# Layer 3's edge part as one program for each engine, with source logits from one-hot products and a softmax on chip

**Profile.** The page is one execution under the profiler, slowest core; times in us unless marked ns, Lnnn a source line. Parts: engine busy times, 40 slices in busy tenths (PEclk is TensorE's granted clock), DMA queues, the critical chain, the costliest instruction groups (busy, mean ns, idle before and its releaser), DMA issues. The chain is left out here.

```text
span 2598.8 us, 37930 instructions
## 1 busy us (share of the span) xinstructions
PE 1983.8 (76%) x7862; PEld 1193.3 (46%) x7875; DVE 1422.1 (55%) x3379; ACT 831.3 (32%) x2050; POOL 848.5 (33%) x862
## 2 busy tenths in 40 slices
PE   5580089696698798985669999999998498545593
PEld 2230023153354444442258888888887254323251
DVE  5765467365200466861257777777776474231464
ACT  0210034200210102641157777777776000201000
POOL 0287065174000464620033333333331000047471
PEclk9795589798799899997879999999999699765796
DMA  1110466275200575623144444444442570010471
GB/s 52 59 40 8 105 199 170 57 201 169 102 0 5 160 214 147 199 70 130 45 146 141 141 139 139 139 139 139 139 140 84 182 220 19 33 24 7 119 204 54
DMA packets 137101, 290.94 MB, mean 112 GB/s; under 512 B 43594, under 2 KB 51375, under 8 KB 136396
## 3 DMA queue, kind: packets, MB, share of 16 engines
q0 software_dynamic: 60352, 183.84, 26.0%
q1 hardware_dynamic: 73644, 102.70, 11.9%
q10 hardware_dynamic: 3040, 3.65, 0.5%
HBM read 249.82 MB, written 40.20 MB: 112 GB/s over the span
## 5 line engine op out<-in xcount | busy, mean ns | idle before, releaser
L1004 PE MATMUL psum<-gb,oh 128*128 128x512 f32 x504 | 282.2, 651 | 0.0
L709 POOL DMA_INDIRECT gb<-d_ts,srcI x168 | 160.9, 958 | 344.7 <-ACTq L1179 251.3
L1512 ACT ACTIVATE units<-psum,bkvc,gkvc 128x128 f32<-128x128 f32 x672 | 239.5, 445 | 1.0 <-PE psum L1466 1.0
L1415 POOL DMA_INDIRECT qg<-d_tq,dstI x84 | 79.3, 944 | 361.0 <-DVE lg L1572 359.8
L709 POOL DMA_INDIRECT sg<-d_tes,srcI x84 | 79.2, 943 | 345.3 <-POOLq L221 320.0
L981 DVE TENSOR_TENSOR gb<-gb,wt 128x512 f32<-128x512 f32 x252 | 172.4, 684 | 0.1
L1283 PE MATMUL psum<-msgs,marks 128*128 128x512 f32 x336 | 167.5, 623 | 3.6 <-DVE msgs L1244 2.6
L979 DVE TENSOR_SCALAR oh<-lane,dloc 128x128 f32<-128x128 f32 x252 | 73.9, 293 | 154.2 <-PE psum L1004 102.5
L1422 POOL DMA_INDIRECT ea<-in_edge_attr,idI x84 | 79.1, 942 | 230.4 <-POOLq L1354 185.4
L1001 PEld LDWEIGHTS psum<-wt,oh 128*128 128x128 f32 x504 | 93.9, 196 | 117.7 <-issue 116.6
L1504 ACT ACTIVATE hid<-hid,nb,rs 128x512 f32<-128x512 f32 x168 | 128.0, 809 | 53.1 <-DVE nb L1551 53.1
(11 more groups left out here) (318 smaller groups left out, 4338.6 us busy)
## 6 DMA issues: line engine op xcount, KB each, us to landing
d_vd<-vout SPq DMA_DIRECT2D x84, 256.0 KB, 3.5
gb<-d_vd SPq DMA_DIRECT2D x21, 1024.0 KB, 5.5
W<-in_L_gnn_W SPq DMA_DIRECT2D x2, 4096.0 KB, 19.7
spread<-d_dlocd SPq DMA_DIRECT2D x6, 896.0 KB, 5.9
h3r<-d_h3d SPq DMA_DIRECT2D x84, 64.0 KB, 3.4
Wqkv<-in_L_gnn_Wqkv SPq DMA_DIRECT2D x1, 3072.0 KB
d_h3d<-h SPq DMA_DIRECT2D x21, 128.0 KB, 2.3
gb<-d_ts,srcI POOLq DMA_INDIRECT x168, 3.8
```

What stands on the lines that cost most here:

```text
L709: g.indirect_dma_start(buf[:, u, :], None, table[:, :], bass.IndirectOffsetOnAxis(ap=index[:, t:t + 1], axis=0)).then_inc(got[k][u], 16)
L1004: pe.matmul(e.acc[:, bass.ds(blk * D, D)], e.oh[:, u, :], e.gb2[:, u, :], start=False, stop=True, skip_group_check=True).then_inc(used, 1)
L1512: i = a.activation(e.units[:, (4 * k + c) * P:(4 * k + c + 1) * P], e.ps[3 + k][:, c * P:(c + 1) * P], ACT.Relu, scale=e.gkvc[:, 4 * k + c ...
```

**Old kernel.**

| what | before |
|---|---|
| time of the profiled execution | 2600.55 us |
| its span | 2598.8 us |
| TensorE busy, share of the span | 1983.8 us, 76% |
| VectorE busy | 1422.1 us, 55% |
| GpSimd busy | 848.5 us, 33% |
| block that turns W3, first to last operation | 2261.83 to 2266.2 us |
| granted clock in the logits stage, 2308 to 2408 us | 0.50 |
| granted clock from 2408 to 2440 us | 0.58 |
| granted clock in the sums, 2440 to 2555 us | 0.96 |
| data moved in the sums, 2470 to 2500 us | 203 GB/s, DMA engines 71% busy |
| 128 x 512 product of VectorE from PSUM (times `asrc`) | 692 ns |
| one of the two passes of a message tile's product, at full clock | 0.43 us |

**Task.**

```python
h = (x @ W.T).reshape(n, h_, d_)
src, dst = (edge_index[0], edge_index[1])
h_src = h[src]
e_src = jnp.einsum('ehd,hd->eh', h_src, a_src)
e_dst = jnp.einsum('ehd,hd->eh', h[dst], a_dst)
e = jax.nn.leaky_relu(e_src + e_dst, NEG_SLOPE)
e = e * (1.0 + et_emb[edge_type])
e = e * edge_weight[:, None]
e_max = jnp.zeros((n, h_), x.dtype).at[dst].max(e)
e = jnp.exp(e - e_max[dst])
e_sum = jnp.zeros((n, h_), x.dtype).at[dst].add(e)
alpha = e / (e_sum[dst] + 1e-10)
msg = h_src * alpha[:, :, None]
out = jnp.zeros((n, h_, d_), x.dtype).at[dst].add(msg).reshape(n, h_ * d_)
```

**Change tried.** The source logits are no longer gathered. The source's number is split into lane and block; both are broadcast from DRAM over the partitions, and a one-hot of the lane times the table (in three bf16 parts for 5 blocks and 8 heads, 120 columns) gives 120 candidates for each edge, from which a mask by block and a 0/1 matrix `pick` take the 8 wanted. The destination's logits are made in the same way. The logits stay in SBUF; the softmax turns them by TensorE into rows of 128 slots for 84 tiles and runs its scans there. Logits, softmax and sums are one block with one list for each engine, unrolled, so GpSimd begins to fetch message rows (28 tiles are held) at the start of it. The weights go into the sums as high and low f32r parts, 16 columns. The block that turns W3 also makes the digits, the masks and the scans' penalties. The scratch buffers are laid out anew. `divide_parts` adds the two parts before dividing. The core of the diff, with blank lines left out (`segment_rows` supplies `near_sync`, `near_vector` and `near_tensor`: three loads of shifted destinations, two comparisons of 84 x 128, one product for whole rows, and copies of the penalties for 8 heads):

```diff
--- before.py
+++ after.py
+class SegmentSoftmax:
...
+    def tensor(self, pe):
+        e, H = self.e, self.H
+        for h in range(H):
+            i = pe.transpose(self.A[:, h * P:(h + 1) * P], e.lgA[:, h, :], e.ident[:, :])
+        i.then_inc(self.rows, 1)
+        pe.wait_ge(self.edges, 2)
+        pe.transpose(self.ends_ps[0:64, 0:NT], e.ends[0:NT, :], e.ident[0:NT, 0:NT]).then_inc(self.turned, 1)
+        pe.wait_ge(self.carried, 2)
+        pe.transpose(self.ends_ps[0:NT, P:P + 64], e.carry[0:64, 1:1 + NT], e.ident[0:64, 0:64]).then_inc(self.turned, 1)
+    def weights_back(self, pe):
+        e = self.e
+        pe.wait_ge(self.exped, 1)
+        for k, (first, n) in enumerate(self.groups):
+            for h in range(n):
+                i = pe.transpose(self.back_ps[k][:, h * NT:(h + 1) * NT], e.segF[0:NT, first + h, :], e.ident[0:NT, 0:NT])
+            i.then_inc(self.back, 1)
+    def scalar(self, a):
+        e, H = self.e, self.H
+        a.wait_ge(self.edges, 2)
+        a.activation(e.segA[0:NT, :, :].rearrange("p h l -> p (h l)"), self.A, ACT.Copy).then_inc(self.copied, 1)
+        a.wait_ge(self.centred, 1)
+        a.activation(e.segF[0:NT, :, :], e.segB[0:NT, :, :], ACT.Exp, scale=-1.0).then_inc(self.exped, 1)
+        for k, (first, n) in enumerate(self.groups):
+            a.wait_ge(self.back, k + 1)
+            a.activation(e.wt[:, first:first + n, :], self.back_ps[k][:, 0:n * NT].rearrange("p (h t) -> p h t", h=n),
+                         ACT.Copy).then_inc(self.laid, 1)
+            a.activation(e.wparts[:, :, 0, first:first + n], self.back_ps[k][:, 0:n * NT].rearrange("p (h t) -> p t h", h=n),
+                         ACT.Copy).then_inc(self.laid, 1)
+    def vector(self, v):
+        e, H = self.e, self.H
+        st = Steps(v, self.steps)
+        A3 = self.A.rearrange("p (h l) -> p h l", h=H)
+        F, B = e.segF[0:NT, :, :], e.segB[0:NT, :, :]
+        def flat(t):
+            return t.rearrange("p h l -> p (h l)")
+        penF, penB = (flat(e.rowpen[0:NT, k, 0:H, :]) for k in range(2))
+        v.wait_ge(self.rows, 1)
+        st(v.tensor_tensor_scan(flat(F), penF, self.A, -BIG, ALU.add, ALU.max))
+        st(v.tensor_tensor_scan(flat(B)[:, ::-1], penB[:, ::-1], self.A[:, ::-1], -BIG, ALU.add, ALU.max))
+        st.settle()
+        v.tensor_copy(e.ends[0:NT, 0:H], F[:, :, P - 1]).then_inc(self.edges, 1)
+        v.tensor_copy(e.ends[0:NT, 32:32 + H], B[:, :, 0]).then_inc(self.edges, 1)
+        v.wait_ge(self.turned, 1)
+        v.tensor_tensor_scan(e.carry[0:H, 2:2 + NT], e.wholes[0:H, :], self.ends_ps[0:H, 0:NT], -BIG,
+                             ALU.add, ALU.max).then_inc(self.carried, 1)
+        v.tensor_tensor_scan(e.carry[32:32 + H, 0:NT][:, ::-1], e.wholes[32:32 + H, :][:, ::-1],
+                             self.ends_ps[32:32 + H, 0:NT][:, ::-1], -BIG, ALU.add, ALU.max).then_inc(self.carried, 1)
+        v.wait_ge(self.copied, 1)
+        v.wait_ge(self.turned, 2)
+        for k, lane in ((0, 0), (1, P - 1)):
+            st(v.scalar_tensor_tensor(out=A3[:, :, lane], in0=self.ends_ps[0:NT, P + 32 * k:P + 32 * k + H],
+                                      scalar=e.joins[0:NT, k:k + 1], in1=e.segA[0:NT, :, lane], op0=ALU.add, op1=ALU.max))
+        st.settle()
+        st(v.tensor_tensor_scan(flat(F), penF, self.A, -BIG, ALU.add, ALU.max))
+        st.settle()
+        st(v.tensor_tensor_scan(flat(B)[:, ::-1], penB[:, ::-1], flat(F)[:, ::-1], -BIG, ALU.add, ALU.max))
+        st.settle()
+        if self.floor_zero:
+            v.scalar_tensor_tensor(out=B, in0=B, scalar=0.0, in1=e.segA[0:NT, :, :], op0=ALU.max,
+                                   op1=ALU.subtract).then_inc(self.centred, 1)
+        else:
+            v.tensor_tensor(B, B, e.segA[0:NT, :, :], ALU.subtract).then_inc(self.centred, 1)
+    def low_parts(self, v):
+        e, H = self.e, self.H
+        v.wait_ge(self.laid, 2 * len(self.groups))
+        v.tensor_tensor(e.wparts[:, :, 1, 0:H], e.wt[:, 0:H, :].rearrange("p h t -> p t h"), e.wparts[:, :, 0, 0:H],
+                        ALU.subtract).then_inc(self.parted, 1)
...
+class WeightedSums:
...
+    def gpsimd(self, g, first, last):
+        e = self.e
+        for t in range(first, last):
+            if t >= self.slots:
+                g.wait_ge(self.msg, t + 1 - self.slots)
+            g.indirect_dma_start(e.held[:, t % self.slots, :], None, self.table[:, :],
+                                 bass.IndirectOffsetOnAxis(ap=e.srcI[:, t:t + 1], axis=0)
+                                 ).then_inc(self.got[t % self.slots // U], 16)
+    def marks(self, v, it):
+        e, k = self.e, it % self.MARK_TURNS * U
+        if it >= NI:
+            return
+        if it >= self.MARK_TURNS:
+            v.wait_ge(self.used, (it - self.MARK_TURNS + 1) * U)
+        v.tensor_tensor(e.oh[:, k:k + U, :], e.lane[:, None, :].to_broadcast([P, U, P]),
+                        e.dloc[:, it * U:(it + 1) * U, None].to_broadcast([P, U, P]), ALU.is_equal).then_inc(self.marked, 1)
+    def vector(self, v):
+        e, H = self.e, self.H
+        for it in range(NI):
+            turn_slot = it % (self.slots // U)
+            v.wait_ge(self.got[turn_slot], (it // (self.slots // U) + 1) * 16 * U)
+            for u in range(U):
+                t = it * U + u
+                if t >= U:
+                    v.wait_ge(self.used, t + 1 - U)
+                v.tensor_tensor(e.gb2[:, u, :].rearrange("p (h d) -> p h d", h=H),
+                                e.held[:, t % self.slots, :].rearrange("p (h d) -> p h d", h=H),
+                                e.wt[:, 0:H, t:t + 1].to_broadcast([P, H, D // H]), ALU.mult).then_inc(self.msg, 1)
+                if u == 1:
+                    self.marks(v, it + 2)
+    def clear(self, pe):
+        e = self.e
+        for k in (6, 0, 1, 2, 3, 4):
+            pe.matmul(e.ps[k][:, :], e.zeros[:, 0:P], e.zeros[:, :], start=True, stop=True)
+    def tensor(self, pe, parted):
+        e, H = self.e, self.H
+        pe.wait_ge(parted, 1)
+        for it in range(NI):
+            for u, blk in enumerate(node_blocks(e, it * U, U)):
+                t = it * U + u
+                mark = e.oh[:, it % self.MARK_TURNS * U + u, :]
+                pe.wait_ge(self.marked, it + 1)
+                pe.matmul(e.ps[6][:, bass.ds(blk * 32, 2 * H)], mark,
+                          e.wparts[:, t, :, 0:H].rearrange("p k h -> p (k h)"), start=False, stop=True, skip_group_check=True)
+                pe.wait_ge(self.msg, t + 1)
+                pe.matmul(e.acc[:, bass.ds(blk * D, D)], mark.bitcast(F32), e.gb2[:, u, :], start=False, stop=True,
+                          skip_group_check=True).then_inc(self.used, 1)
...
+class SourceLogits:
...
+    def sync(self, sp):
+        e, C = self.e, self.RING * U * P
+        for c in range(NI // self.RING):
+            if c >= 2:
+                sp.wait_ge(self.kept, (c - 1) * self.RING)
+            for k in range(2):
+                sp.dma_start(e.spread2[:, c % 2, k, :], e.srcd[k:k + 1, c * C:(c + 1) * C].to_broadcast([P, C])
+                             ).then_inc(self.spread[c % 2], 16)
+    def of_turn(self, it):
+        at = it % self.RING * (U * P)
+        return self.e.spread2[:, it // self.RING % 2, :, at:at + U * P]
+    def vector(self, v):
+        e, H = self.e, 8
+        def marks(it):
+            c = it // self.RING
+            v.wait_ge(self.spread[c % 2], (c // 2 + 1) * 32)
+            if it >= 2:
+                v.wait_ge(self.src, it - 1)
+            v.tensor_scalar(e.ohS[:, it % 2, :], self.of_turn(it)[:, 0, :], e.laneP[:, 0:1], None,
+                            ALU.is_equal).then_inc(self.marked, 1)
+        def keep(it):
+            v.wait_ge(self.src, it + 1)
+            if it >= 2:
+                v.wait_ge(self.added, it - 1)
+            v.scalar_tensor_tensor(out=e.keptS[0:120, it % 2, :], in0=self.of_turn(it)[0:120, 1, :], scalar=e.blkP[0:120, 0:1],
+                                   in1=e.ps[it % 2][0:120, :], op0=ALU.is_equal, op1=ALU.mult).then_inc(self.kept, 1)
+        def finish(it):
+            ps = e.ps[4 + it % 2][:, 0:U * H]
+            v.wait_ge(self.added, it + 1)
+            if it >= 2:
+                v.wait_ge(self.done, it - 1)
+            v.tensor_scalar(e.lg3[:, it % 2, :], ps, 0.2, None, ALU.mult).then_inc(self.leaked, 1)
+            v.wait_ge(self.leaked, 2 * it + 1)
+            v.tensor_tensor(e.lg3[:, it % 2, :], e.lg3[:, it % 2, :], ps, ALU.max).then_inc(self.leaked, 1)
+            v.wait_ge(self.leaked, 2 * it + 2)
+            v.tensor_tensor(e.lgA[:, :, it * U:(it + 1) * U], e.lg3[:, it % 2, :].rearrange("p (u h) -> p h u", u=U),
+                            e.fac[:, it * U:(it + 1) * U, :].rearrange("p u h -> p h u"), ALU.mult).then_inc(self.done, 1)
+        marks(0)
+        for it in range(NI):
+            if it + 1 < NI:
+                marks(it + 1)
+            keep(it)
+            if it >= 1:
```

(207 more changed lines are left out.)

146 lines of the change are left out of this document (100 added, 46 removed).

**Forecast.** One chain of stages was taken to set the end: logits minus 53, softmax minus 5, sums minus 21, preparation plus 8, store about minus 1, in sum minus 72 us, giving 2530 us, between 2500 and 2560.

**After the run.** New time over old: 0.964, so faster.

The changed kernel takes 2508.62 us (median of 4 runs, 2505.14 to 2513.35) against 2602.91 us: ratio 0.964, 95% interval 0.962 to 0.966, or 94.3 us less. The profiled execution has a span of 2509.1 us, 89.7 us less than before. Its granted clock is 0.877 over the whole span, before it was 0.869.

A forecast was written before the change was run, and what follows sets the result against it.

The forecast's parts named there:

- The logits: Logits stage, gathers out of its path: 2.3 us a turn, 48 us for 100.6, minus 53.
- The softmax: Between logits and sums: DRAM trips go, longer scans, transposes and PSUM clearing come; 27 us for 32, minus 5.
- The scans: In the softmax: scans of 1024 for 672, 2.4 us for 1.56, worked out by length.
- the clearing of PSUM: Counted in the softmax's 27 us, as a cost paid at a low clock.
- The sums: Message sums, TensorE staying the limit: 4.6 us a turn, 97 us for 118, minus 21.
- Preparation and store: New preparation in the block that turns W3, mostly on VectorE, plus 8 us; merged store saves about 1.
- The fetch of rows during the logits: Message rows called no limit: 56 left at 1.26 us are 71 us.
- The way to the other side: One-hot turns cost 6 us, sums gain nothing, preparation and clearing add 15: 2630 us; slower given 0.04.

**Why the forecast held, and which of its terms missed.**

The forecast was 2530 us, 72 us less than before; 2508.62 us were measured, 94.3 us less, inside the range that was given and 21 us below its middle. The direction and the three places of the gain were right; several terms were too small.

**The main cause.** In the old logits GpSimd gathered 8 source logits for each tile at 1.25 us a tile, and VectorE waited for them, so a turn of four tiles took 5.03 us. The change makes these logits by products instead, in a turn of 1.50 us when its indices are there, and the stretch from the first logits to the first scan falls from 108.7 to 50.6 us, the largest part of the gain; the sums give 29.0 us and the softmax 6.4 us. That the gathers alone can set this pace is shown by putting them back into the changed kernel: the stretch is 107.3 us again and the kernel takes 2578.81 us (of these 70 us more, 8.8 lie ahead of layer 3 and are not theirs). But a second limit lay close below. With the gathers alone taken out of the old kernel it gained 19.3 us (2605.33 to 2586.05), and the stretch fell only to 95.0 us, as TensorE's looped turn took 4.29 us. With its loops written out as well it fell to 80.9 us, and the kernel took 2564.93 us. The other 30 us of the stretch (80.9 to 50.6 us) belong to the new form: 24 us in the turns, which have wide products for four tiles without reads of block numbers and no transposes, and 6 us between the last turn and the first scan, where the trip to DRAM was. No run takes these parts one by one.

**The logits, forecast 48 us for 100.6 in twenty turns.** VectorE's logits last 48.4 us (2310.20 to 2358.65), so this term holds. The forecast put a turn at 2.3 us with shared DMA engines in it; a fed turn takes 1.50 us, and the rest is 15.8 us of waits inside the stage for broadcast indices. With the fetch of the message rows held back until the logits were done, the DMA engines were 39% instead of 72% busy in the logits, and the waits for indices, those ahead of the first mark included, fell from 23.7 to 13.7 us. The Trainium skill's page "DMA: Bandwidth & Descriptors", section "Issuing engines are not separate DMA queues", says that transfers started by the scalar, sync or gpsimd engine run on the same 16 DMA engines and interleave; these numbers agree.

**The softmax, forecast 27 us for 32.1.** From VectorE's first operation on the last turn's sums to its first message 20.3 us pass (2358.08 to 2378.38). The scans were sized well, 2.28 us for a forecast 2.4. The step that failed is the clearing of PSUM, counted as if VectorE waited for it here. VectorE begins its messages while TensorE clears (8.02 us, at a granted clock of 0.66 on average, between the two levels), and TensorE takes the first weight product at 2383.41, as its timeline in the kernel after shows:

```profile
2374.78 1.38 PE L1607 MATMUL psum<-ident,segF 84*128 84x84 f32 x8 [7.72 <-ACT segF L1615]
2375.95 8.02 PE L1753 MATMUL psum<-zeros 128*128 128x512 f32 x12
2383.41 0.57 PE L1763 MATMUL psum<-wparts,oh 128*128 128x16 f32 x1
```

So the clearing is paid in the sums' stretch instead, some 5 us after VectorE's first message.

**The sums, forecast 97 us for 118.** They took 89.3 us although they also hold those 5 us, and this is the term with the largest error. The forecast's limit was right: TensorE is busy for all 30.00 us of a piece of the new sums. The mis-sized step is the turn, put at 4.6 us. In steady flow it takes 3.97 us, as two of VectorE's marks in the kernel after show, which lie fifteen turns apart (a mark is the one-hot comparison for the four tiles of a turn, a message a fetched row times its weight):

```profile
2391.78 0.69 DVE L1732 TENSOR_TENSOR oh<-lane,dloc 128x512 fp32r<-128x512 f32 x1 [0.78 <-PE psum L1766]
...
2451.40 0.69 DVE L1732 TENSOR_TENSOR oh<-lane,dloc 128x512 fp32r<-128x512 f32 x1 [0.74 <-PE psum L1766]
```

The two wide passes of four tiles are 3.44 us of a turn; the forecast left 1.16 us for all else and 0.53 us was measured. Before, a turn took 5.24 us in steady flow, and the runs account for the 1.27 us between: 0.36 us went when the loops of the old kernel were written out (4.88 us), 0.44 us is what the transposes of weights in each turn cost when they were put back into the changed kernel (4.42 for 3.97 us), and 0.44 us is the one narrow pass of two, by the traces 0.11 us a tile (1.08 to 0.97 us). In 21 turns that is 26 of the 29.0 us.

The old sums had a second limit too. VectorE waited for no row in them, as its marks in the kernel before show, but GpSimd fetched the rows at about 1.31 us a tile, 5.3 us a turn:

```profile
L709 POOL DMA_INDIRECT gb<-d_th,srcI x84 | 84.8, 1010 | 52.8 <-SPq L942 27.5 <-DVE gb L981 13.4 <-issue 11.9
...
L979 DVE TENSOR_SCALAR oh<-lane,dloc 128x128 f32<-128x128 f32 x84 | 24.6, 293 | 52.8 <-PE psum L1004 34.2 <-ACT wt L967 12.3 <-issue 6.3
```

Written straight, with the gathers kept, the old sums fell only from 118.3 to 113.7 us, since VectorE then waited 12.8 us for rows. With 28 rows fetched ahead this limit is out of the way: the changed kernel's sums took 101.6 us when the fetch was held back until the logits were done.

The Trainium skill's page "Runtime: NRT & Kernel Launch", section "Instruction fetch mechanics", says that branching breaks the sequential prefetch of instructions, and gives this as one reason why kernels prefer full unrolling. The direction agrees: with the loops written out TensorE's turn of the old logits without gathers went from 4.29 to 3.60 us, and that of the old sums from 5.24 to 4.88 us. No row here shows the fetching itself, and constant waits and dropped empty instructions changed with it.

**Preparation and store, forecast +8 and -1.** The stretch with the preparation grew by 6.3 us. The stretch from the node product to the first logits fell by 4.1 us, but the merged store is hardly the reason: with the gathers alone taken out of the old kernel it fell by 3.7 us, as VectorE no longer waits for the first of them. The forecast had counted the gathers only from the first turn on.

**The fetch of rows during the logits** was read rightly as no limit, but it is also hardly a gain: it costs the logits 9.9 us by sharing the DMA engines and saves the sums 12.3 us.

**The way to the other side,** a slower kernel with turns of 6 us in the new logits from crossed waits and shared DMA engines, did not come: TensorE stayed at half clock all through the logits (granted clock 0.50) and was busy for 30.72 of 48 us, far from full. With index waits counted in, a turn took 2.3 us.

**What to carry to other kernels.**

When a wait ends last on one engine, look at once for the next limit under it: idle time "for nothing that the profile shows" counts like work. Here the gathers' 5.03 us a turn hid TensorE's 4.29 us, 15% less. So taking out the gathers alone gained 19.3 us, though VectorE had waited 95.3 us for them, writing out the loops alone gained 6.7 us, mostly in the sums, and both together gained 37.0 us, more than their sum. A gather issued tile by tile had a pace of its own here, the same for 8 values and for 512 while the logits ran; take small gathers off it first, and give what is left a head start that fits between its pace and the consumer's. And compare turns in steady flow beside whole stretches: a stretch that begins later can hide half of what a turn costs (4.7 us shown for the 9.3 us of the transposes).

**What the hardware showed that was not expected.**

- A gather of 8 values for each of 128 slots holds GpSimd as long as one of 512: 0.94 us and 0.95 us during the logits, with 0.30 us between two, 1.25 us a tile in both, though one moves 4 KB and the other 256 KB. During the sums the wide ones were slower, 1.01 us on average before and 1.05 us with the old loops written out, so 1.31 and 1.35 us a tile; what slows them there was not tried. The Trainium skill's page "Perfetto Trace Analysis", section "DMA Instruction — SWDGE (GPSIMD)", says that the profiled end of such an instruction is the end of making descriptors and not of moving data; that both widths last the same during the logits agrees.
- In the old logits without gathers TensorE stood idle for 1.39 us in each turn of the loop with no wait shown, and for about 1.0 us once the loop was written out, so most of it was not the loop.
- The same code ahead of layer 3 ended 6.3 and 8.8 us later in two of the traces than in the changed kernel's (first statistics of x at 2260.92 and 2263.43 us for 2254.66), so differences of some microseconds between medians of different kernels are not to be put down to the stage that was edited.
